# Graph attention block: softmax probabilities transposed in 32x32 blocks by VectorE and carried through DRAM, P.V two steps later, rows normalised on GpSimd

### What is the reference?

```python
def block(x, Wqkv, bqkv, Wproj, bproj, adj):      # x (64, 128, 512)
    h = relu((x - mean) / sqrt(var + 1e-5))       # over the last axis
    q, k, v = split(h @ Wqkv + bqkv)              # 16 heads of 32 each
    scores = einsum('bhnd,bhmd->bhnm', q, k) / sqrt(32)
    scores = where(adj + eye > 0, scores, finfo.min)
    attn = softmax(scores, axis=-1)               # (64, 16, 128, 128)
    y = einsum('bhnm,bhmd->bhnd', attn, v)
    return x + (y.reshape(b, n, 512) @ Wproj + bproj)
```

### What was edited?

The four TensorE transposes of the probabilities of a step, and ScalarE's four copies of them out of PSUM, go. In their place VectorE turns each quad of probabilities in 32x32 blocks within SBUF (`turn`), four transfers of 32 partitions each write these blocks to a DRAM buffer (1 MB a graph), and one transfer reads the buffer back into `pt` (1 MB), so that every block lands on the partitions of its keys. P.V of a graph and its output projection run two steps after its scores (before: P.V in the same step, projection one step later). The transfers two to four to DRAM wait for P.V of the graph before. The normalisation of the rows of x moves from VectorE to GpSimd. The order of VectorE's work in a step is changed, and scores wait for the masking of the graph before.

```diff
-        pt = sb("pt", [P, QUADS, CHUNKS * N])
+        turned = sb("turned", [P, 2, BLOCKS, HEADS * QUADRANT])
+        pt = sb("pt", [P, BLOCKS, HEADS * QUADRANT])
...
+        blocks_dram = [nc.dram_tensor(f"blocks{n}", [BLOCKS, QUADRANT, BLOCKS, HEADS * QUADRANT], F32, kind="Internal").ap()
+                       for n in range(2)]
...
+            def blocks_to_dram(b, slot):
+                sp.wait_ge(turned_ready, 4 * (b + 1))
+                for n in range(BLOCKS):
+                    if n == 1:
+                        wait(sp, pv_done, b)
+                    sp.dma_start(blocks_dram[slot][:, :, n, :].rearrange("k r e -> r k e"),
+                                 turned[QUADRANT * n:QUADRANT * (n + 1), slot, :, :]).then_inc(blocks_out, 16)
+            def blocks_from_dram(b, slot):
+                sp.wait_ge(blocks_out, 16 * BLOCKS * (b + 1))
+                sp.dma_start(pt[:, :, :], blocks_dram[slot].rearrange("k r b e -> (k r) b e")).then_inc(pt_loaded, 16)
+            def attention_part(i, t):
+                a = 4 * (i - 2) + t
+                known = isinstance(a, int)
+                if not known or a >= 3:
+                    store(a - 3, (t - 3) % 2)
+                slot = (t - 1) % 2
+                if not known or 1 <= a <= BATCHES:
+                    blocks_to_dram(a - 1, slot)
+                    wait(sp, stored[slot], 16 * (2 * (i - 2) + (t - 1) // 2))
+                    sp.dma_start(residual[:, slot, :], x[bass.ds(a - 1, 1)].rearrange("b n e -> (b n) e")).then_inc(res_loaded[slot], 16)
+                    blocks_from_dram(a - 1, slot)
...
+            def normalise(i, t):
+                f, slot = 4 * i + t, t % 2
+                rows = x_arrival(i, t)[0]
+                nc.gpsimd.tensor_scalar(rows, rows, mean_var[:, slot, 0:1], rstd[:, slot, :],
+                                        ALU.subtract, ALU.mult).then_inc(normed_ready, 1)
 
             def step(i, t, par, front, middle, attention, opening):
                 a = 4 * (i - 2) + t
                 if attention:
-                    if not opening:
-                        bias_previous(i, t)
+                    if not (isinstance(a, int) and a < 2):
+                        bias_earlier(i, t)
                     normalise_probs(a, 0)
                 if front:
                     inverse_std(4 * i + t, t % 2)
+                    if attention:
+                        pool.wait_ge(rstd_ready, 4 * i + t + 1)
                 if attention:
                     normalise_probs(a, 1)
+                    if front:
+                        normalise(i, t)
                     normalise_probs(a, 2)
                     normalise_probs(a, 3)
...
-            def pt_quad(a, j):
-                act.wait_ge(pt_in_psum, 4 * a + j + 1)
-                wait(act, pv_done, a)
-                nc.scalar.activation(pt[:, j, :], ps_quad[j][:, :], ACT.Copy).then_inc(pt_ready, 1)
...
                 if attention:
-                    if not opening:
-                        yt_high(a - 1)
                     exp_quad(a, 0)
                 if middle:
                     keep_k(m, i, t, par)
                 if attention:
                     exp_quad(a, 1)
+                    if not (isinstance(a, int) and a < 2):
+                        yt_high(a - 2)
                     exp_quad(a, 2)
                     keep_v(a, t % 2)
                     exp_quad(a, 3)
-                    pt_quad(a, 0)
-                    pt_quad(a, 1)
                 if middle:
                     keep_q(m, i, t, par, attention)
-                if attention:
-                    pt_quad(a, 2)
-                    pt_quad(a, 3)
                 if front:
                     ht_high(i, t, par)
...
+            def turn(a, j, slot):
+                dve.wait_ge(probs_ready, 4 * a + j + 1)
+                wait(dve, blocks_out, 16 * BLOCKS * (a - 1))
+                blocks = turned[:, slot, :, CHUNKS * QUADRANT * j:CHUNKS * QUADRANT * (j + 1)]
+                nc.vector.transpose(blocks.rearrange("p k (c n) -> p c k n", c=CHUNKS),
+                                    probs[:, j, :].rearrange("p (c k n) -> p c k n", c=CHUNKS, k=BLOCKS)).then_inc(turned_ready, 1)
...
-                early = isinstance(i, int) and i == 2 and t < 2
-                if not early:
-                    add_residual(a - 2, t % 2)
+                first = a if isinstance(a, int) else BATCHES
+                if first >= 3:
+                    add_residual(a - 3, (t - 3) % 2)
+                if first >= 1:
+                    turn(a - 1, 2, (t - 1) % 2)
                 masked_max(a, 0)
+                if first >= 1:
+                    turn(a - 1, 3, (t - 1) % 2)
                 masked_max(a, 1)
                 if front:
                     row_stats(i, t)
+                invert_sum(a, 0)
                 if front:
                     dve.wait_ge(stats_ready, f + 1)
                 masked_max(a, 2)
-                invert_sum(a, 0)
-                masked_max(a, 3)
-                invert_sum(a, 1)
                 if front:
                     moments(f, t % 2)
-                if not opening:
-                    yt_low(a - 1)
+                if first >= 2:
+                    yt_low(a - 2)
+                invert_sum(a, 1)
+                masked_max(a, 3)
+                turn(a, 0, t % 2)
                 invert_sum(a, 2)
-                if front:
-                    normalise(i, t)
-                invert_sum(a, 3)
+                turn(a, 1, t % 2)
                 if front:
                     low_ht(i, t, par)
+                invert_sum(a, 3)
...
                         if c == 0:
-                            wait(pe, pt_ready, 4 * a + j - 3)
+                            wait(pe, scores_masked, 4 * a + j - 3)
...
-            def transpose_probs(a, j):
-                pe.wait_ge(probs_ready, 4 * a + j + 1)
-                for c in range(CHUNKS):
-                    last = nc.tensor.transpose(ps_quad[j][:, N * c:N * (c + 1)], probs[:, j, N * c:N * (c + 1)], identity[:, :])
-                last.then_inc(pt_in_psum, 1)
-
-            def pv(i, t):
-                a = 4 * (i - 2) + t
+            def pv(a, slot):
                 if isinstance(a, int) and a == 0:
                     pe.wait_ge(out_bias_ready, 1)
                 pe.wait_ge(v_ready, a + 1)
                 wait(pe, yt_ready, a)
-                pe.wait_ge(pt_ready, 4 * (a + 1))
+                pe.wait_ge(pt_loaded, 16 * (a + 1))
+                keys = pt[:, :, :].rearrange("p b (h n) -> p h b n", h=HEADS)
                 for c in range(CHUNKS):
                     for j in range(QUADS):
                         h = QUADS * c + j
                         last = nc.tensor.matmul(ps_yt[QUADRANT * j:QUADRANT * (j + 1), N * c:N * (c + 1)],
-                                                v[:, t % 2, DH * h:DH * (h + 1)],
-                                                pt[:, j, N * c:N * (c + 1)], start=True, stop=True)
+                                                v[:, slot, DH * h:DH * (h + 1)],
+                                                keys[:, CHUNKS * j + c, :, :], start=True, stop=True)
                 last.then_inc(pv_done, 1)
...
+                if opening:
+                    project_bv()
+                if not (isinstance(a, int) and a < 2):
+                    pv(a - 2, t % 2)
                 v_half(i, t, par, 0)
                 v_half(i, t, par, 1)
-                transpose_probs(a, 0)
                 if middle:
                     q_half(i, t, par, 0, attention)
-                transpose_probs(a, 1)
-                if middle:
                     q_half(i, t, par, 1, attention)
-                transpose_probs(a, 2)
                 if front:
                     transpose_rows(i, t)
-                if opening:
-                    project_bv()
-                else:
-                    proj_half(a - 1, a + 1, 0)
-                transpose_probs(a, 3)
-                if not opening:
-                    proj_half(a - 1, a + 1, 1)
-                pv(i, t)
+                if not (isinstance(a, int) and a < 2):
+                    proj_half(a - 2, a + 1, 0)
+                    proj_half(a - 2, a + 1, 1)
...
-            proj_half(BATCHES - 1, BATCHES, 0)
-            proj_half(BATCHES - 1, BATCHES, 1)
+            for b in (BATCHES - 2, BATCHES - 1):
+                pv(b, b % 2)
+                if b == BATCHES - 1:
+                    pe.wait_ge(out_ready, b)
+                proj_half(b, BATCHES, 0)
+                proj_half(b, BATCHES, 1)
```

More of the change, by code:

```diff
@@ L43, in graph_attention_block @@
     QUADS = HEADS // CHUNKS
+    BLOCKS = N // QUADRANT
     DH = E // HEADS
@@ L143, in graph_attention_block @@
         probs_ready = sem("probs_ready")
-        pt_in_psum = sem("pt_in_psum")
-        pt_ready = sem("pt_ready")
+        turned_ready = sem("turned_ready")
+        blocks_out = sem("blocks_out")
+        pt_loaded = sem("pt_loaded")
```

(39 more changed lines are left out.)

### What does the profiler show before the change?

One profiled execution on the slowest core, in us unless ns is written; L12 is line 12 of the kernel. 1 busy time (PEld: TensorE's weight loads), 2 busy tenths in 40 slices (PEclk: granted clock), 3 DMA queues, 4 the chain that ended last, 5 costly groups with the idle time before them and its releaser, 6 DMA issues.

```text
span 1139.4 us, 24203 instructions
## 1 busy us (share of the span) xinstructions
PE 1056.9 (93%) x8460; PEld 826.8 (73%) x8460; DVE 625.1 (55%) x1228; ACT 724.1 (64%) x2631; POOL 386.5 (34%) x391
## 2 busy tenths in 40 slices
PE   6889999989999899998999989999899999999877
PEld 4677777767777677776777767777677777778655
DVE  6645655645655546555456545565465565554443
ACT  4557766747666477665676656676566766677664
POOL 1224324424334244232343332442323433443332
PEclk9999999999999899998999989999899999999998
DMA  6101111110111101111111111011111111011111
GB/s 223 47 28 39 57 45 44 54 58 29 56 44 41 58 29 56 57 38 49 38 47 57 48 39 57 29 56 57 30 57 38 47 57 57 29 38 39 38 38 38
DMA packets 30459, 56.54 MB, mean 50 GB/s; under 512 B 3456, under 2 KB 3584, under 8 KB 30336
## 3 DMA queue, kind: packets, MB, share of 16 engines
q1 hardware_dynamic: 30336, 54.87, 14.4%
HBM read 38.08 MB, written 16.78 MB: 48 GB/s over the span
## 4 chain that ended last, share of the span: by engine, by line
issue 57%; POOL 20%; PE 15%; DVE 6%; DMA 1%; ACT 1%; POOLq 1%
POOL probs L267 14%; POOL residual L261 5%; PE ps_vo L549 5%; PE ps_qk L549 3%; DVE probs L442 3%; PE ps_quad L633 2%; PE ps_quad L625 2%; PE ps_yt L646 1%; DMA x_in<-in_x 1%; DVE neg_max L447 1%; POOL rstd L254 1%; DVE stats L389 1%; PE ps_ht L657 0%; POOLq L265 0%; DVE inv_sum L452 0%
## 5 line engine op out<-in xcount | busy, mean ns | idle before, releaser
L267 POOL TENSOR_TENSOR probs<-probs,inv_sum 128x512 f32<-128x512 f32 x256 | 272.1, 1081 | 661.8 <-DVE inv_sum L452 661.8
L309 ACT ACTIVATE probs<-probs,neg_max 128x128 f32<-128x128 f32 x1024 | 396.8, 393 | 148.1 <-DVE neg_max L447 148.1
L442 DVE SCALAR_TENSOR_TENSOR probs<-ps_quad,mask_bias 128x512 f32<-128x512 f32 x256 | 174.2, 681 | 112.4 <-PE ps_quad L625 101.9
L549 PE MATMUL ps_qk<-ht_hi,wqkv_hi 128*128 128x512 f32 x496 | 217.3, 438 | 1.5 <-DVE ht_lo L413 1.5
L413 DVE SCALAR_TENSOR_TENSOR ht_lo<-ps_ht,ht_hi 128x512 fp32r<-128x512 f32 x61 | 42.2, 692 | 296.6 <-ACT ht_hi L342 296.6
L336 ACT ACTIVATE pt<-ps_quad 128x512 f32<-128x512 f32 x256 | 144.1, 591 | 95.6 <-PE ps_quad L633 95.6
L633 PE MATMUL ps_quad<-identity,probs 128*128 128x128 f32 x1024 | 162.6, 282 | 42.9 <-POOL probs L267 37.3
L633 PEld LDWEIGHTS ps_quad<-identity,probs 128*128 128x128 f32 x1024 | 119.8, 142 | 111.4 <-POOL probs L267 92.9
L549 PE MATMUL ps_qk<-ht_lo,wqkv_hi 128*128 128x512 f32 x496 | 199.6, 402 | 0.0
L549 PE MATMUL ps_qk<-ht_hi,wqkv_lo 128*128 128x512 f32 x496 | 198.8, 401 | 0.0
L309 ACT ACTIVATION_READ_ACCUMULATOR probs<-probs,neg_max 128x1 f32 x1024 | 196.5, 192 | 0.0
(11 more groups left out here) (74 smaller groups left out, 1198.2 us busy)
## 6 DMA issues: line engine op xcount, KB each, us to landing
residual<-in_x SPq DMA_DIRECT2D x66, 256.0 KB, 2.6
out<-residual SPq DMA_DIRECT2D x64, 256.0 KB, 2.7
x_in<-in_x SPq DMA_DIRECT2D x62, 256.0 KB, 2.8
probs<-in_w_qkv SPq DMA_DIRECT2D x1, 1024.0 KB, 6.6
pt<-in_w_qkv SPq DMA_DIRECT2D x1, 1024.0 KB, 8.9
qt<-in_w_qkv SPq DMA_DIRECT2D x1, 1024.0 KB, 9.8
kt<-in_w_proj SPq DMA_DIRECT2D x1, 1024.0 KB, 12.0
out_bias<-in_b_proj SPq DMA_DIRECT2D x1, 256.0 KB, 7.6
```

The source lines that it names most:

```text
L267: nc.gpsimd.tensor_tensor(by_head(probs[:, j, :]), by_head(probs[:, j, :]), inv_sum[:, heads].unsqueeze(2).to_broadcast([P, CHUNKS, N]), A ...
L309: last = nc.scalar.activation(tile, tile, ACT.Exp, bias=neg_max[:, at:at + 1], scale=-1.0, accum_out=row_sum[:, at:at + 1])
L442: nc.vector.scalar_tensor_tensor(out=by_head(probs[:, j, :]), in0=by_head(ps_quad[j][:, :]), scalar=-SCALE, in1=mask_bias[:, :].unsqueeze( ...
L549: done = nc.tensor.matmul(out_tile, s(k), m(k), start=(first and k == ks[0] and n == 0), stop=(last and k == ks[-1] and n == 2))
```

### What were the times without the change?

| what | value |
|---|---|
| time, median of 3 (lowest to highest) | 1142.89 us (1141.44 to 1143.6) |
| profiled execution, its own time / its span | 1141.17 us / 1139.4 us |
| PE busy | 1056.9 us (93%) |
| ScalarE (ACT) busy | 724.1 us (64%) |
| VectorE (DVE) busy | 625.1 us (55%) |
| GpSimd (POOL) busy | 386.5 us (34%) |
| granted TensorE clock, mean | 0.981 |
| DMA | 56.54 MB; the main queue takes 14.4% of 16 engines' span |
| 256 KB of rows, DRAM to SBUF or back, issue to landing | 2.6 to 2.8 us, median |
| one step, from one graph's scores to the next's | 16.75 us |
| 500 to 700 us: PE / DVE / ACT / POOL busy | 185.68 / 109.23 / 126.87 / 69.84 us |

### What did the forecast say?

The prediction took TensorE to bound the steady loop before, its step falling from 16.75 to 14.8 us, with VectorE's chain near 14 us. Sum: 1143 - 117 (60 steps x 1.95) + 12 at the end = 1038 us, range 995 to 1100.

### Did it help?

Faster: a run takes 11.3% less time than it did.

The changed kernel takes 1013.13 us (median of 3, 1011.68 to 1014.74), against 1142.89 us before: a ratio of 0.8867, 95% interval 0.8842 to 0.8892. The profiled execution's span is 1011.3 us.

What follows compares the result with a forecast made beforehand.

Steps and rivals of the forecast that it cites:

- Transposes with their waits cost 2.6 us a step, TensorE alone would need 14.15: TensorE's steady stream: four transpose groups cost 1.10, 0.69 and twice about 0.4 us; removing them leaves 14.15 of 16.75 us.
- VectorE's chain comes to about 14 us, GpSimd's rows may be late; 14.8 us a step: Steady step after the change: VectorE's ordered work sums to about 14 us, GpSimd's rows some tenths late; 14.8 us taken.
- The path that was named: VectorE's order: residual, turns and masks, fourth mask, fourth exp, Q's copy, rows' high part, low part, last reciprocal; about 14 us.
- the second clause: GpSimd's row normalisation may arrive some tenths of a us after TensorE wants it.
- P.V to P.V through DRAM takes 12.5 us, below the step: Transfer loop: 4.5 us for 768 KB out, 5.5 for 1 MB back, 1 for P.V, about 1.5 of issues.
- At half the rate the loop becomes 17.5 us and the time 1200 us: Strongest way to slower: 32-partition writes and the read run at half the assumed rate beside row transfers; slower had chance 0.10.
- the forecast's own 4.5 us out and 5.5 us back: Transfer loop's terms: 768 KB written to DRAM in 4.5 us, 1 MB read back in 5.5 us.
- 60 steps gain 117 us, the end pays 12: Whole run: 60 steps x 1.95 us saved; the last graph's unhidden trip through DRAM adds some 12 us.

### Why was the prediction right, and where its sum was off?

**The main cause.** The changed kernel takes 11.3% less time because TensorE, whose in-order stream bounds the steady loop, no longer transposes the probabilities. A steady step fell from 16.75 to 14.44 us. With the transposes left in the kernel before but reading the identity, so that they no longer waited for GpSimd's probabilities, the step fell by 1.06 us to 15.69: that is their waiting. From there to 14.15 us, the step without transposes when no other engine holds TensorE up (the changed kernel with the rows normalised on VectorE again), are 1.54 us: their own time. Of these 2.60 us the change keeps 2.31, as it adds a wait of 0.29 for the rows that GpSimd now normalises. The way back agrees: with 16 transposes a step put into the changed kernel where they wait for nothing, the step rose to 15.89 us and TensorE was busy in all of a stretch of 200 us. P.V two steps later and VectorE's new order were not tried by themselves; the 0.20 us between 15.69 and 15.89 leave them little to explain.

**"Transposes with their waits cost 2.6 us a step, TensorE alone would need 14.15."** Right: 1.06 us of waiting and 1.54 of work, and the step was 14.15 us once the rows came in time. That it fits to 0.01 us is partly luck, as 16 transposes in one block ahead of P.V cost 1.74 us and not 1.54.

**"VectorE's chain comes to about 14 us, GpSimd's rows may be late; 14.8 us a step."** This is the step that missed, in size and in part in its path. The path that was named, through the fourth exp, Q's copy and the low part of the rows to the last reciprocal, had slack: VectorE idles about 2.1 us a step ahead of that low part. What sets 14.44 us is a loop over three engines: VectorE from the addition of the residual to the second reciprocal of a step, 7.8 us; GpSimd's second product with the probabilities and the rows, 3.2 us; TensorE's row transposes and projection, 3.5 us, which release the next residual. So the second clause held: GpSimd takes 2083 ns to normalise 128x512, and TensorE starts the row transposes 0.24 us late for it. When the normalisation was given back to VectorE the loop came open and the step fell to 14.15 us, though VectorE had more to do. The turns cost 695 ns, as a reduction of the same tile (686) suggested. Over 60 steps the 0.36 us too much are 22 of the 25 us by which the forecast of 1038 us was too high.

**"P.V to P.V through DRAM takes 12.5 us, below the step."** Right in the steady loop. From P.V's start at 601.43 to the landing of the read, issued at 607.86 and 4.9 us long, are 11.3 us in a step of 14.44. With the transfers out and back left out, the steady step was 14.43 us.

**"At half the rate the loop becomes 17.5 us and the time 1200 us."** This way to the other side did not come, and its sum is off: with the forecast's own 4.5 us out and 5.5 us back, half the rate for both makes 22.5 us, not 17.5.

**"60 steps gain 117 us, the end pays 12."** The signs and the mechanism held, both sizes were low. All steps together gained 146.7 us, of which 12.6 lie in the first three, where P.V and the projection are not yet there; the end paid 17.3 us, since those two steps of P.V and projection also come back behind the last scores. Of that, 11.5 us are the trip itself: with its transfers left out the kernel took 981.55 us and its end 27.9 us instead of 39.4.

**What the prediction did not see.** At the five jumps of the loop the changed kernel loses 25.7 us over its median step, the kernel before 28.0. Most of it need not be lost: it is 5.4 us without the DRAM trip, 4.9 with the rows normalised on VectorE, 6.4 with 16 transposes a step added, but 33.1 in the kernel before with transposes that wait for no probabilities. TensorE stands 3.9 to 4.3 us at each jump before the change and 2.7 to 3.1 after it, and the mean granted clock of the next step is 0.84 to 0.90 and 0.81 to 0.90; in the kernels where it stands less than 1 us that clock stays 1.00. The Trainium skill ("Runtime: NRT & Kernel Launch", Instruction fetch mechanics) says that a taken branch to a target outside the pages held makes the engine wait for a fetch. The traces fit this as far as they show that "issue", not a semaphore, ends the wait; that it is a fetch, and what decides between 0.8 and 3.1 us, stays open, as no run isolated it.

**The rows on GpSimd were a loss.** With that part of the change alone undone, the kernel took 974.05 us, 39.1 less. Of the 43.1 us between the two profiled spans, 13.9 are 48 steps of 0.29 us and 20.8 are the excess at the jumps, whose cause is open.

### What carries over to other kernels?

Where one in-order engine bounds the loop, price a piece of its work as its own time plus the holes beside it, by the starts of its neighbours in the timeline; here that gave the floor of the new step, 14.15 us. The round trip through DRAM, 2 MB a step, cost the steady step nothing with P.V two steps later, but it was paid once at the end (11.5 us), and leaving it out also took 20 us from the jumps. Idle-looking engines still matter where their result has a deadline: check when each moved result is due, not only how busy its new engine is. In a hardware loop, look at the steps at the jumps separately from the median step.

### What did the runs show of the hardware that was not expected?

- The same normalisation of 128x512 fp32 (subtract, multiply, with per-row scalars) took 2083 ns on GpSimd and 539 ns on VectorE. In the kernel before, its median on VectorE was 1254 ns, at a place where GpSimd was multiplying probabilities (in the step of 599.86 us it ran from 608.49 for 1.25 us, GpSimd's products from 608.42 for 3.22). It was 539 ns where the rows were given back to VectorE at a place where GpSimd had just finished a product (GpSimd's ended at 605.72, VectorE's began at 605.82). So its duration went with what GpSimd did at that moment; that sharing is the cause was not tried by itself.
- VectorE turned 128x512 fp32 in 32x32 blocks in 695 ns, at two thirds DMA load and with GpSimd at work. The Trainium skill ("VectorE: DVE Perf Modes", The three transpose paths) says that this engine transposes 32x32 blocks only, independently of each other; that is the shape used here, and why the blocks have to travel.
- Four writes of 256 KB from 32 partitions each landed in 3.5 us (median) and a read of 1 MB in 4.9 us, while the 256 KB loads of rows beside them slowed from 2.8 to 5.2 us, without a cost to a steady step.
- After TensorE stood 3.1 us the granted clock of the next 16.1 us averaged 0.90, after 1.74 us that of the next 17.7 us also 0.90; after 0.85 us it stayed 1.00.
